# Filling products of TensorE taken out behind the context loop of an eight-core transformer kernel

### Which function is being tuned?

```python
x = x + xattn0(ctx, layernorm(x), mask, ...)   # 16 heads over 2048 + 128 keys: the loop over context tiles
x = x + attn0(layernorm(x), ...)               # softplus squared, causal, 16 heads of 8      "a_"
x = x + moe0(layernorm(x), ...)                # 8 experts, top 2, and a shared one           "f_"
x = x + softmax(layernorm(x) @ ctx.T) @ ctx    # one head over the 2048 raw keys              "x_"
x = x + encoder(layernorm(x), rel_bias, ...)   # 16 heads, relative bias, feed-forward        "e_"
x = x + moe1(layernorm(x), ...)                # ternary weights, top 1, and a shared one     "g_"
```

### What was edited?

All 27 calls of `keep_warm` behind the loop are removed, 49 products in all: 46 of 512 columns and, in `centred_turn`, which is called three times, 3 of 256 columns. Those of the prologue, 23 products, stay. Nothing else is touched.

```diff
             def centred_turn(name, row, added, which):
                 ...
                 mm(tl[:, 0:R], row, ident[0:R, 0:R], True, False)
-                keep_warm(1, 256)
                 pe.wait_ge(ln_mean, DEFERRED.index(which) + 1)
...
             turn(0, 1)
-            keep_warm(1)
             turn(1, 2)
-            keep_warm(5)
             pe.wait_ge(h_ready, 1)
             full(pe.transpose(start("a_hT")[:, 0:P], h, ident))
-            keep_warm(2)
             pe.wait_ge(read["a_hT"], 1)
...
-            keep_warm(1)
             pe.wait_ge(read["a_v"], 1)
-            keep_warm(3)
...
-            keep_warm(2)
             pe.wait_ge(a_out, 1)
...
-            keep_warm(2)
             pe.wait_ge(read["a_oT"], 1)
...
-            keep_warm(2)
             centred_turn("f_hT", own, "a_proj", LN_F)
-            keep_warm(1)
             pe.wait_ge(read["f_hT"], 1)
...
             turn(2, 4)
-            keep_warm(1)
...
-            keep_warm(3)
             centred_turn("x_hT", own, "f_y", LN_C)
-            keep_warm(1)
             pe.wait_ge(read["x_hT"], 1)
...
             centred_turn("e_hT", own, "x_o1", LN_E)
-            keep_warm(1)
             pe.wait_ge(read["e_hT"], 1)
...
             turn(6, 7)
-            keep_warm(2)
             turn(7, 8)
-            keep_warm(1)
             turn(8, 10)
-            keep_warm(1)
             pe.wait_ge(e_q, 1)
...
-            keep_warm(3)
             pe.wait_ge(e_out, 1)
...
-            keep_warm(1)
             pe.wait_ge(read["e_oT"], 1)
...
-            keep_warm(1)
             pe.wait_ge(read["e_zT"], 1)
...
             turn(12, 13)
-            keep_warm(4)
             turn(13, 14)
-            keep_warm(4)
             turn(14, 15)
-            keep_warm(2)
             pe.wait_ge(h_ready, 2)
             full(pe.transpose(start("g_hT")[:, 0:R], h[0:R, :], ident[0:R, 0:R]))
-            keep_warm(2)
             pe.wait_ge(read["g_hT"], 1)
```

### What did one profiled run look like?

One profiled execution on the slowest core, in us unless ns is written; L12 is line 12 of the kernel. 1 busy time (PEld: TensorE's weight loads), 2 busy tenths in 40 slices (PEclk: granted clock), 3 DMA queues, 4 the chain that ended last, 5 costly groups with the idle time before them and its releaser, 6 DMA issues.

```text
span 213.8 us, 3908 instructions; the slowest of 8 cores (213.0 to 213.8 us)
## 1 busy us (share of the span) xinstructions
PE 202.7 (95%) x1312; PEld 150.4 (70%) x1312; DVE 167.0 (78%) x452; ACT 148.4 (69%) x282; POOL 66.8 (31%) x90
## 2 busy tenths in 40 slices
PE   7989988999999999999999999999999999998994
PEld 2567667688788888787888888888756375675542
DVE  3399959658899789899799899899774556786572
ACT  3458647986789879999879889797835274174540
POOL 4144992399830266520365420000010200100300
PEclk9999999999999999999999999999999999999999
DMA  4999975000000000000095000000030000000000
GB/s 58 258 295 131 268 272 196 11 2 0 0 0 3 2 0 3 2 0 0 3 244 173 0 2 0 5 0 0 0 113 0 3 2 0 3 0 3 0 0 6
DMA packets 7090, 10.99 MB, mean 51 GB/s; under 512 B 768, under 2 KB 4512, under 8 KB 6944
## 3 DMA queue, kind: packets, MB, share of 16 engines
q1 hardware_dynamic: 6640, 10.38, 17.9%
q10 hardware_dynamic: 432, 0.38, 0.9%
HBM read 10.72 MB, written 0.03 MB: 50 GB/s over the span
## 4 chain that ended last, share of the span: by engine, by line
PE 78%; DVE 9%; DMA 4%; ACT 4%; issue 2%; POOL 1%; SPq 0%; POOLq 0%; DVEq 0%
PE ps_s L527 26%; PE ps_o L527 24%; PE mx L527 20%; PE setup L527 5%; DMA xf<-in_ctx 4%; DVE stats L1366 2%; ACT wvo L1095 1%; PE setup L578 1%; POOL lrs L1844 1%; DVE arena L1670 1%; ACT prob L1147 1%; DVE mv L1372 1%; DVE Ql L1423 1%; DVE xf L1380 1%; ACT arena L1270 0%
## 5 line engine op out<-in xcount | busy, mean ns | idle before, releaser
L1147 ACT ACTIVATE prob<-ps_s,maskb 128x512 f32<-128x512 f32 x68 | 46.9, 690 | 5.9 <-PE ps_s L527 4.9
L1153 ACT CAST probh<-prob 128x512 fp32r<-128x512 f32 x68 | 42.2, 620 | 9.9 <-PE ps_o L527 7.9
L1430 DVE CUSTOM_DVE_ANT_0 junk<-mx,maskrow 128x512 bf16<-128x512 f32 x64 | 41.8, 688 | 7.3 <-PE mx L527 7.2
L453 POOL TENSOR_TENSOR probl<-prob,probh 128x512 fp32r<-128x512 f32 x25 | 32.3, 1294 | 23.2 <-ACT probh L1153 23.2
L453 DVE TENSOR_TENSOR probl<-prob,probh 128x512 fp32r<-128x512 f32 x42 | 31.2, 747 | 2.6 <-ACT probh L1153 2.2
L527 PE MATMUL ps_s<-Ql,xTh 128*128 128x512 f32 x68 | 27.4, 403 | 0.6 <-ACT prob L1147 0.4
L527 PE MATMUL mx<-xTh,Qh 128*128 128x512 f32 (+1 forms) x80 | 26.7, 392 | 0.3
L527 PE MATMUL ps_s<-Qh,xTl 128*128 128x512 f32 x68 | 26.8, 394 | 0.0
L527 PE MATMUL ps_s<-Qh,xTh 128*128 128x512 f32 x68 | 26.8, 394 | 0.0
L527 PE MATMUL ps_o<-probl,xh 128*128 128x512 f32 x63 | 25.5, 405 | 0.0
L527 PE MATMUL ps_o<-probh,xl 128*128 128x512 f32 x63 | 24.7, 393 | 0.0
(11 more groups left out here) (354 smaller groups left out, 353.1 us busy)
## 6 DMA issues: line engine op xcount, KB each, us to landing
w2q<-in_w SPq DMA_DIRECT2D x1, 1152.0 KB, 15.7
xf<-in_ctx SPq DMA_DIRECT2D x2, 512.0 KB, 8.3
xf<-in_ctxT SPq DMA_DIRECT2D x1, 1024.0 KB, 6.1
wkT<-in_ctx SPq DMA_DIRECT2D x1, 1024.0 KB, 7.6
wsq<-in_squares SPq DMA_DIRECT2D x1, 652.0 KB, 10.7
prob<-in_swiglu_out SPq DMA_DIRECT2D x1, 576.0 KB, 4.6
arena<-in_Wkv SPq DMA_DIRECT2D x1, 512.0 KB, 11.6
arena<-in_Wout SPq DMA_DIRECT2D x1, 512.0 KB, 12.6
```

The lines of the kernel that those rows point to most:

```text
L453: eng.tensor_tensor(probl[:, n % 3, :], prob[:, n % 3, :], probh[:, n % 3, :].bitcast(F32), ALU.subtract).then_inc(s_pl[low_engine(n)], 1)
L1147: act.activation(prob[:, n % 3, :], ps_s[n % 2][:, :], ACT.Exp, bias=maskb[:, i:i + 1]).then_inc(s_exp, 1)
L1153: act.copy(probh[:, n % 3, :], prob[:, n % 3, :]).then_inc(s_ph, 1)
L1430: mx_done(dve.tensor_tensor_reduce(junk[:, MX_NUMBER[step] % MXB, :], mx[:, :], maskrow[:, 512 * c:512 * c + 512], 1.0, -3.0e38, ALU.add, ...
```

### How fast was the old version?

| | before |
|---|---|
| device time, median of 3 (range) | 215.72 us (215.56 to 215.80) |
| the profiled execution's own time | 215.81 us |
| its span (first to last instruction, slowest core) | 213.8 us |
| spans of the eight cores | 213.0 to 213.8 us |
| mean granted clock of TensorE | 1.000 on seven cores, 0.997 on core 4 |
| PE busy | 202.7 us (95%), 1312 products |
| filling products `ps_o<-warm` | 72, of which 49 behind the loop |
| last product of the loop, last product of the tail | about 155 us, about 210.6 us |
| filling products on the chain that ended last, behind 158 us | at least 6.24 us in 13 pieces |
| TensorE's idle time by the list of waits, 154 to 214 us | eight waits, the longest 0.9 us |

### What was predicted before the run?

Behind the loop TensorE was taken as bound by a chain of small products and the copies and statistics between them; 215.7 - 1.5 (fills freed) + 5 (dense work) + 2 (small products) = 221.2 us, range 217.0 to 227.0.

### Faster or slower?

Change in run time: +3.6%.

Without the filling products behind the loop the kernel took 224.22 us (median of 4 runs, 222.10 to 226.36), against 215.65 us for the kernel before on the same chip. The ratio is 1.0358, with a 95% interval of 1.0326 to 1.039. (The ratio leaves out the run of 226.36 us as a slow one; the median counts it.) The profiled execution took 224.1 us. The calls taken out are 24 in the kernel's text, 26 as they are executed, and not 27; the products are 49 all the same.

The account below looks back on a forecast made before the run.

Parts of the forecast that it names:

- Direction and main cause: Behind the loop: without fills TensorE's clock falls in the lulls and the kernel gets slower, 221.2 us against 215.7; slower 0.88.
- a short lull is enough: Clock step: core 4 fell to a mean of 0.84 within 3 us of its last products, so short lulls lower the clock.
- Places of the falls: Lulls at 164.9 to 168.6 and 195.7 to 203.8 us on every core, sometimes others; encoder or first attention would add.
- The dense products: First and last mixture of experts: 2.5 us of dense work each at half rate, about 2.5 us more each, 5 together.
- The small products: On the chain inside the lulls: about a dozen slower small products, some 0.15 us each, add 2 us.
- What the fills cost at full clock: Tail chain: removal frees 1.5 us, mostly 0.05 to 0.2 at a dozen places, some 0.5 ahead of the encoder's scores.
- The other side: Tail: remaining small products keep the clock at 1.00, only 1.5 us are freed, 214.2 us; chance of faster 0.08.

### Why was the prediction right, and where its terms were off?

**Direction and main cause: right.** The forecast was that without filling products the clock of TensorE falls in the lulls of the tail (stretches with a few small products) and the kernel takes 221.2 us (217 to 227); it took 224.22 us, 3.0 us more than the sum. The cause is that the array, left with small products and waits of up to 1.7 us, goes to 1.2 GHz for 24 to 31 us of the span of each core (mean granted clock 0.945 to 0.931, so 2 x 0.055 x 218.9 and 2 x 0.069 x 222.3). With the same 49 filling products in place but streaming 64 columns the clock still fell and the kernel took 221.78 us, with 256 columns 219.91 us; so it is the streaming of the array in the waits, and neither the instructions nor the order of the work, that held the clock. The step from the evidence was a bold one: that a short lull is enough was read off a stretch at the end of the kernel in which TensorE was busy in 0.12 of 3.00 us, while in the lull ahead of the first fall of the slowest core (156 to 160 us) it was busy in 2.80 of 4.00 us.

**Places of the falls: the last right, the first earlier than forecast, a third left out of the sum.** Falls were forecast on every core at the first and at the last experts, "and sometimes in the others"; one ahead of the first attention was named only as something that might bring more. All cores fell at 158 to 162 us, already at the start of the first attention, and again at 202 to 206 us, ahead of the last experts. With the 20 fills of the first attention back alone the kernel took 219.27 us, with the 17 behind the encoder's outputs back alone 221.50 us, with both 216.68 us. So each of the two groups gives back time of its own, and the later falls are not started by the first. They are not independent of it either: with the first group back six cores fell at 176 us, in the sublayer with the raw context, where without any fills two did. This third fall was left out of the sum. It was there on the two slowest cores in the profiled execution, and the 2.17 us that the slowest one lost in that sublayer are most of the 3.0 us that the forecast lacked.

**The dense products: nearly right, a little too high.** Two times 2.5 us of wide products were to take twice as long. They took 4.54 us in place of 2.47 and 4.63 in place of 2.48: 2.07 and 2.15 us more, where 2.5 each had been forecast. Of the first only 1.61 us showed at the end of that sublayer; no run isolates what took up the rest.

**The small products: too low.** The term was 2 us for all lulls together. The first attention alone, up to the router of the first experts, lost 2.04 us, because the clock fell at its start and not at its end; the stretch of the last experts lost another 2.85 - 2.15 = 0.70 us beside its wide products.

**What the fills cost at full clock: mis-sized.** The forecast freed 1.5 us, from a dozen places and 0.5 us ahead of the encoder's scores. The 0.5 was right (0.56 us on the slowest core). In the whole, a core that kept its clock with the 12 middle fills out was 0.66 us quicker through the tail. A core that kept it up to the turn ahead of the last experts, with the fills behind the encoder's outputs out, gained nothing there. In the first attention fills of half the width freed 0.14 us at full clock; what its 20 fills cost as a whole stays open, as every core fell without them. What was measured is 0.8 us, half of the forecast: the copy or the statistic that a fill stands beside ends just as late in most places, so most of the fills' 6.24 us on the chain were free.

**The other side: ruled out.** It was that the remaining small products keep the clock. Even with all 49 fills left in, at 256 columns each, no core kept it. The sum as it should have been, for the slowest core: 0.43 (a later start of the tail) + 2.04 + 1.61 + 2.17 + 2.85 + 0.01 - 0.56 = 8.55 us on its span, against the forecast -1.5 + 5 + 2 = 5.5.

### What carries over to other kernels?

Where a chain of small products follows dense work, judge a filling product by the granted clock and not by its share of the chain: 49 of them cost 0.8 us here as far as that was measured, and without them the kernel took 8.6 us more. Take fills away in groups and look at every core, since with the middle 12 out four cores got quicker and four slower, and the kernel lost 0.5%. A fall costs roughly by the time spent at the lower level: behind the first transposition of the tail the cores lost 0.22 to 0.28 us for each microsecond (5.4 us for 24 on core 3, 8.1 for 31 on core 2). Fill first the lulls ahead of wide products: put back alone, the fills ahead of the first experts gave back 4.95 us, those ahead of the last 2.7 us, and the 12 between 1.1 us.

### What did the runs show of the hardware that was not expected?

- The clock fell although no wait of TensorE was over 1.7 us and it was busy in 2.80 of 4.00 us (156 to 160 us on core 2), most of it in products of 8 to 129 columns.
- After a fall a busy TensorE does not bring the clock back at once, nor after the same time on each core. With the middle fills alone in place, core 4 was at 0.50 from 160 to 180 us, and busy in 8.78 of the last 9 us of it, about half of that in the experts' wide products; in the kernel without fills most cores were back by 175 us, and core 1 was back at 1.00 from about 164 to 167 us and then low again to 174 us.
- Eight cores with one program and nearly the same times fell at different moments (158 to 162 us), and runs of one kernel spread more: the three runs that the ratio counts took 222.10 to 224.34 us, against 215.56 to 215.80 us with the fills.
- The Trainium skill, "TensorE: Matmul & The Clock Gate", in the note on the peak-current limiter of Part 1, says that the clock of a die is held lower once three of its cores run dense products. Here all eight cores ran the dense loop (93.8 to 94.0 us busy of 94, 60 to 154 us) at a granted clock of 1.00, and in the loop three products of 512 columns took 0.69 to 0.70 us together, so this kernel does not agree with it, and the measurement decides.
